# SyncE in the expert phase: two row tiles in one transfer, and the first experts' loads placed in the attention before

## The chip, the cores and the metric

One core of a Trainium2 chip. Its engines are PE (TensorE matmul, with PEld for its weight loads), DVE (VectorE), ACT (ScalarE), POOL (GpSimd) and SP (SyncE, which here only issues transfers); 16 DMA engines move data between HBM and the on-chip memories. Each engine has its own instruction stream, and streams wait for each other by semaphores. The metric is the device time of one execution in microseconds; the kernel before took 1042.72 us (median of three runs, 1036.45 to 1045.15).

## The reference

Two transformer layers over 8 x 256 tokens of width 256, 16 heads. Each layer is a cross attention and a feed-forward; the first layer's feed-forward is a mixture of 64 experts of which each token uses 8:

```python
x = x + attention0(layernorm(x), ctx, ctx)
x = x + experts(layernorm(x))          # below
x = x + attention1(layernorm(x), ctx)  # projections Wq, Wk, Wv, Wo, causal
x = x + blocks(layernorm(x))           # 16 hidden blocks, 4 open per token

def experts(x):                        # 2048 tokens, E = 64, F = 192
    scores = softmax(x @ gate_w.T)
    w, ids = top_k(scores, 8); w = w / w.sum()
    # for each expert e, over the rows of the tokens that chose it:
    h = silu(rows @ w_gate[e].T) * (rows @ w_up[e].T)
    out = h @ w_down[e].T
    return sum over a token's 8 outputs of w * out
```

## The kernel before

It runs in blocks, one after the other: `prepare` (layer norm, bf16 parts of queries and keys), the first attention, the experts, the second attention, `finish`.

**The first attention** (`attention` with the side work `Route`) goes over 16 steps (`STEPS`), half a batch of heads each. SyncE's stream in a step loads the next step's stacked queries and keys (`load_stacks`, L326: 192, 128 and 64 KB, for queries and for keys), writes the maxima rows of the step before (L450), and, in the first eight steps, one blank transfer (`Route.sync`, L851). `Route` takes each finished batch through the second layer norm, the router, the top 8 and the place of each token in its experts' lists. Every expert has a list of `LIST` = 2304 rows of `ROW` = 352 numbers (1408 bytes) in HBM (`k.sorted`): 256 normalised values, 64 weights, and 64 places as 16-bit numbers. GpSimd scatters the rows of a batch into the lists with 16 indirect transfers of 128 rows (L892), 128 in all. The blank transfers zero the first 128 rows of every list, eight experts each.

After the last step `Route` also projects the keys and values of the second attention (`project_keys` on PE, `copy_keys` and `middle_keys` on ScalarE, `rest_keys` and `low_keys` on VectorE, `write_keys` on SyncE, batch by batch, with a ring of four), while VectorE makes the experts' tables (`make_tables`, L1005): experts ordered by their counts, the begin of each row tile in the list (`begins`), which of its rows are valid (`valid`), where invalid rows go (`spare`), and a table for tiles left over (`rest`). PE turns two of these tables with a matmul of a diagonal (L1128, L1131).

**The experts** (L1177) take the 64 experts in order of their counts: 4 of four tiles of 128 rows, 28 of three, 32 of two, 164 tiles. For expert q, SyncE waits for buffers (three of rows, three of weights), reads the expert's number and the begin of each tile from the tables with `value_load`, issues one transfer for each tile (L1275), one for the gate and up weights (L1236), and three for the down weights of expert q-1 (L1240 to L1242). PE turns the rows (L1349), makes gate, mixed and up products (L1367 to L1369, each operand cut into a high and a low part), and the down products (L1383 to L1385) of the expert before. ScalarE rounds weights, rows and hidden values to their high parts, does silu and weighs the outputs; VectorE makes the low parts, the hidden products (L1537, L1541) and the places. GpSimd scatters each tile of outputs (L1321). The order on each engine is fixed in the code. The "rest" branch runs only where an expert has more tiles than its place in the order has; in the profiled execution it is not taken.

Of the kernel before, what the change touches and what calls it, by code (L numbers as in the profile page):

```python
# [7 lines left out]
F32 = mybir.dt.float32  # L8
F32R = mybir.dt.float32r
BF16 = mybir.dt.bfloat16  # L10
# [28 lines left out]
STATIC = sum(KIND_TILES)  # L39
REST = 112  # L40
# [4 lines left out]
ROUTE_RING = 3  # L45

# [638 lines left out]
class Route:  # L685
# [8 lines left out]
    def open(self, nc, k, ctx, sem, ps):  # L694
# [10 lines left out]
        self.spare_i = sb("spare_i", [P, E, MOST], I32)  # L705
        self.reset = sb("reset", [P, 2, E], F32)
# [7 lines left out]
        self.blank = sb("blank", [P, ROW], F32)  # L714
# [38 lines left out]
        self.kinds_ready, self.rest_ready = sem("kinds_ready"), sem("rest_ready")  # L753
        self.wk = sb("wk", [P, DC, DC, P], F32)
# [96 lines left out]
    def sync(self, sp, st):  # L851
        n = 4 * st[0] + st[1]
        if n < 8:
            sp.wait_ge(self.blank_set, 1)
            lists = self.k.sorted.rearrange("(e n) w -> n e w", e=EXPERTS)[0:P, 8 * n:8 * n + 8]
            sp.dma_start(lists, self.blank[:].unsqueeze(1).to_broadcast([P, 8, ROW])).then_inc(self.blanked, 16)

    def sync_last(self, sp):
        for b in range(BATCH):
            self.write_keys(sp, b)  # L860
        for j in range(KEYS):
            sp.wait_ge(self.keys_out[j], 32 * BATCH // KEYS)
        sp.wait_ge(self.blanked, 16 * 8)

    def gpsimd(self, pool):
# [11 lines left out]
        nc.gpsimd.memset(self.reset[:, 1, 0:1], 0.0).then_inc(self.converted, 1)  # L877
        nc.gpsimd.tensor_copy(self.token[:], self.token_i[:]).then_inc(self.converted, 1)
# [30 lines left out]
    def vector(self, dve, st, s, divided):  # L909
# [72 lines left out]
        elif slot == 14:  # L982
# [5 lines left out]
            nc.vector.tensor_scalar(self.idx[:, self.pair(i, u), :], self.top[:], -1.0, float(EXPERTS * LIST + P), ALU.mult, ALU.add).then_inc(self.slots_ready, 1)  # L988
# [16 lines left out]
    def make_tables(self, dve):  # L1005
# [37 lines left out]
        then(nc.vector.tensor_scalar(k.kinds[:], kind_i[0:1], -1.0, float(E - 1), ALU.mult, ALU.add))  # L1043
        then(nc.vector.tensor_copy(picked, kind_n))
        then(nc.vector.tensor_copy(key[0:1], k.kinds[:]))
# [1470 lines left out]
```

## Time and profile before

| | |
|---|---|
| three runs, us | 1042.72, 1036.45, 1045.15 |
| the profiled execution's own time, us | 1037.43 |
| its span, first to last instruction, us | 1035.4 |
| granted TensorE clock, mean | 0.932 |
| busy: PE, DVE, ACT, POOL | 79%, 70%, 58%, 37% |
| DMA, mean over the span | 189 GB/s, 195.90 MB |

The stretches of the execution, by the rows below and the page: `prepare` to about 54 us, the first attention to 242 us, its tables and keys to 302 us, the experts from 302 to about 700 us, then the second attention and the end. How to read it: a timeline row gives start and duration in us, engine, line and instruction, and in brackets how long the engine was idle before it and what ended that. "SPq" is SyncE's queue of transfers; "x2" are two instructions merged into a row. A row of windows gives, for one stretch, the busy time of each engine with its count of instructions, the granted clock, the mean busy share of the DMA engines (packets that overlap can make it more than 1) and the rate in GB/s.

### The profile page before, as it was taken

What the parts mean: (1) busy time and instruction counts of PE and PEld (TensorE: products, weight loads), DVE (VectorE), ACT (ScalarE), POOL (GpSimd) and SP (SyncE); (2) the same over time, 40 slices, a digit from 0 to 9 for tenths busy, and PEclk for the clock granted to TensorE, in tenths of its full rate; (3) what the DMA queues carried; (4) which work ended last, traced back from release to release, by engine and by line L of the source; (5) the groups of instructions that cost most, each with busy time, mean ns of one, the idle gap of its engine ahead of it and who ended that gap; (6) DMA issues with size and microseconds to landing.
All of it is one profiled execution on the core that took longest, in us unless ns stands there. A gap on an engine that the chain in (4) does not pass through costs nothing. (4 is left out here: it accounts for less than half of the span.)

```text
span 1035.4 us, 21260 instructions
## 1 busy us (share of the span) xinstructions
PE 822.8 (79%) x6402; PEld 675.4 (65%) x6421; DVE 724.5 (70%) x2031; ACT 596.9 (58%) x1279; POOL 385.1 (37%) x367
## 2 busy tenths in 40 slices
PE   1167788876548999999998888871688899889998
PEld 1124555444437999988898777861467677668887
DVE  5767788876526787777788888865587876746533
ACT  3435565653226787777787777761155556654343
POOL 4510377677721454444453334340353330021100
PEclk9999888888878999999999999995599999989999
DMA  7799786634666877778787777756778754200001
GB/s 229 203 261 267 243 276 227 202 131 154 218 194 185 244 239 232 231 234 233 236 252 234 220 227 233 229 174 264 211 215 230 221 122 119 87 5 21 1 21 42
DMA packets 112965, 195.90 MB, mean 189 GB/s; under 512 B 18368, under 2 KB 83264, under 8 KB 110544
## 3 DMA queue, kind: packets, MB, share of 16 engines
q1 hardware_dynamic: 96784, 149.93, 50.1%
q0 software_dynamic: 16064, 44.58, 11.6%
q8 instruction: 53, 0.87, 0.4%
q14 instruction: 64, 0.52, 0.2%
HBM read 121.30 MB, written 72.88 MB: 188 GB/s over the span
## 5 line engine op out<-in xcount | busy, mean ns | idle before, releaser
L1321 POOL DMA_INDIRECT expert_outs<-ex_result,ex_places x164 | 166.2, 1013 | 229.8 <-ACT ex_result L1469 197.5
L633 ACT ACTIVATE a_probs<-a_ps 128x512 f32<-128x512 f32 (+1 forms) x256 | 133.0, 539 | 83.1 <-PE a_ps L493 45.6
L892 POOL DMA_INDIRECT expert_rows<-rt_rows,rt_idx x128 | 125.1, 978 | 105.9 <-DVE rt_rows L992 68.4
L1367 PE MATMUL ex_ps<-ex_x_high,ex_gu_high 128*128 128x256 f32 (+2 forms) x384 | 133.0, 346 | 23.1 <-DVE ex_x_low L1529 22.4
L476 PE MATMUL a_ps<-stacked_keys,a_qst 96*128 96x256 bf16 (+1 forms) x512 | 110.8, 288 | 36.6 <-DMA stacked_keys<-k_stack 11.6
L1369 PE MATMUL ex_ps<-ex_x_high,ex_gu_low 128*128 128x256 f32 (+2 forms) x384 | 121.8, 317 | 0.0
L1368 PE MATMUL ex_ps<-ex_x_low,ex_gu_high 128*128 128x256 f32 (+2 forms) x384 | 121.7, 317 | 0.0
L493 PE MATMUL a_ps<-a_qst,stacked_keys 98*128 98x256 bf16 (+1 forms) x512 | 105.0, 276 | 6.2 <-ACT a_probs L633 3.3
L574 DVE TENSOR_REDUCE a_negmax<-a_ps 128x2 f32<-128x512 f32 x128 | 84.7, 685 | 28.8 <-PE a_ps L476 28.2
L571 DVE TENSOR_REDUCE a_blockmax<-a_ps 128x3 f32<-128x384 f32 x128 | 69.9, 552 | 41.0 <-PE a_ps L479 39.6
L1383 PE MATMUL ex_ps<-ex_down_high,ex_hidden_high 128*128 128x256 f32 x328 | 93.2, 284 | 2.3 <-ACT ex_result L1469 2.2
L1367 PEld LDWEIGHTS ex_ps<-ex_x_high,ex_gu_high 128*128 128x128 f32 x384 | 73.7, 192 | 31.3 <-issue 30.3
L1384 PE MATMUL ex_ps<-ex_down_low,ex_hidden_high 128*128 128x256 f32 x328 | 92.7, 283 | 0.0
L1385 PE MATMUL ex_ps<-ex_down_high,ex_hidden_low 128*128 128x256 f32 x328 | 92.5, 282 | 0.0
L476 PEld LDWEIGHTS a_ps<-stacked_keys,a_qst 96*128 96x128 bf16 x512 | 49.5, 106 | 63.3 <-issue 23.6
L1349 PE MATMUL ex_ps<-ident,ex_rows 128*128 128x128 f32 x328 | 54.5, 283 | 26.8 <-DMA ex_rows<-expert_rows 26.5
L1368 PEld LDWEIGHTS ex_ps<-ex_x_low,ex_gu_high 128*128 128x128 f32 x384 | 74.1, 193 | 0.6
L1369 PEld LDWEIGHTS ex_ps<-ex_x_high,ex_gu_low 128*128 128x128 f32 x384 | 73.6, 192 | 1.3
L1462 ACT CAST ex_hidden_high<-ex_hidden 128x512 fp32r<-128x512 f32 (+2 forms) x64 | 47.5, 742 | 45.2 <-DVE ex_hidden L1541 45.2
L1518 DVE TENSOR_TENSOR ex_gu_low<-ex_w_gu,ex_gu_high 128x512 fp32r<-128x512 f32 x64 | 44.3, 693 | 37.3 <-ACT ex_gu_high L1430 36.6
L516 PE MATMUL a_ps<-a_probs,a_v_aug 128*32 128x256 f32 (+1 forms) x1024 | 68.5, 390 | 0.0
L1469 ACT ACTIVATE ex_result<-ex_ps,ex_weight 128x256 f32<-128x256 f32 x164 | 66.9, 468 | 2.7 <-PE ex_ps L1385 1.6
(311 smaller groups left out, 2141.8 us busy)
## 6 DMA issues: line engine op xcount, KB each, us to landing
ex_rows<-expert_rows SPq DMA_DIRECT2D x164, 176.0 KB
ex_w_gu<-in_w_gu_dram SPq DMA_DIRECT2D x64, 384.0 KB
gathered<-expert_outs SPq DMA_DIRECT2D x16, 1024.0 KB, 5.8
expert_rows<-rt_blank SPq DMA_DIRECT2D x8, 1408.0 KB
a_qst<-q_stack SPq DMA_DIRECT2D x32, 192.0 KB, 4.5
stacked_keys<-k_stack SPq DMA_DIRECT2D x32, 192.0 KB, 4.4
ex_w_down<-in_w_down_dram SPq DMA_DIRECT2D x64, 96.0 KB
a_qst<-q_stack SPq DMA_DIRECT2D x32, 128.0 KB, 4.3
```

The costliest lines, as they stand in the source:

```text
L476: last = pe.matmul(bank[:, at:at + keys], qst[0:ROWS, u, s, j * P:(j + 1) * P], kst[0:ROWS, u, s, 0:keys], start=True, stop=True)
L493: last = pe.matmul(bank[:, at:at + SEQ - first], kst[:, u, s, j * P:(j + 1) * P], qst[:, u, s, first:SEQ], start=True, stop=True)
L574: nc.vector.tensor_reduce(negmax[:, u % 2, :, s], ps[:, QK_BANKS[s % 3], :].rearrange("p (j n) -> p j n", j=2), AX.X, ALU.max, negate=True ...
L633: nc.scalar.activation(probs[:, s, 0:cols], ps[:, 2 + s % 2, 0:cols], ACT.Exp, scale=scale).then_inc(exped, 1)
L892: nc.gpsimd.indirect_dma_start(k.sorted, bass.IndirectOffsetOnAxis(ap=self.idx[:, 2 * m + j, s:s + 1], axis=0), self.rows[:, m % ROUTE_RIN ...
L1321: nc.gpsimd.indirect_dma_start(k.outs, bass.IndirectOffsetOnAxis(ap=places[:, t:t + 1], axis=0), result[:, t % R], None).then_inc(placed[t ...
L1367: pe.matmul(bank, high, x_high[:, u, c, 0:tokens], start=(c == 0), stop=False)
L1368: pe.matmul(bank, high, x_low[:, u, c, 0:tokens], start=False, stop=False)
L1369: last = pe.matmul(bank, low, x_high[:, u, c, 0:tokens], start=False, stop=(c == DC - 1))
L1383: pe.matmul(bank, hidden_high[:, u, c, at], down_high[:, u, c, :], start=(c == 0), stop=False)
L1384: pe.matmul(bank, hidden_high[:, u, c, at], down_low[:, u, c, :], start=False, stop=False)
L1385: last = pe.matmul(bank, hidden_low[:, u, c, at], down_high[:, u, c, :], start=False, stop=(c == 1))
```

## The change

Two consecutive tiles of an expert's list now come in one transfer: partition p takes rows 2p and 2p+1 (2816 bytes in a piece). The table that SyncE reads becomes one row of an expert's number and up to two begins, loaded by one instruction without range checks. The blank zone of each list grows from 128 to 256 rows, and the blank transfers with it. Row buffers, weight buffers and their semaphores are made before the first attention (rows share memory with the first attention's queries, gate and up weights with `prepare`'s parts); a fourth weight buffer is added. SyncE loads the weights of the first three experts after the second batch's keys are written, and their rows at the end of its stream in the first attention's block, behind a wait for all scatters. VectorE's table code is replaced, and more key work stands before the rest table. PE makes the rest table's product after all key projections.

```diff
+WIDEST = 2
+SPANS = {t: [(a, min(WIDEST, t - a)) for a in range(0, t, WIDEST)] for t in sorted(set(RANK_TILES))}
+ZONE = P * WIDEST
+AHEAD = 3
+ROWS_RING, WEIGHTS_RING = 3, 4
...
         if n < 8:
             sp.wait_ge(self.blank_set, 1)
-            lists = self.k.sorted.rearrange("(e n) w -> n e w", e=EXPERTS)[0:P, 8 * n:8 * n + 8]
-            sp.dma_start(lists, self.blank[:].unsqueeze(1).to_broadcast([P, 8, ROW])).then_inc(self.blanked, 16)
+            lists = self.k.sorted.rearrange("(e n) w -> e (n w)", e=EXPERTS)[8 * n:8 * n + 8, 0:ZONE * ROW].rearrange("e (p w) -> p e w", p=P)
+            sp.dma_start(lists, self.blank[:].unsqueeze(1).to_broadcast([P, 8, WIDEST * ROW])).then_inc(self.blanked, 16)
...
     def sync_last(self, sp):
-        for b in range(BATCH):
+        k = self.k
+        for b in range(2):
+            self.write_keys(sp, b)
+        sp.wait_ge(self.orders_ready, 1)
+        sp.wait_ge(self.blank_half, 1)
+        for q in range(AHEAD):
+            expert, *_ = load_order(self.nc, sp, k, q)
+            load_gu(sp, k, expert, q, k.gu_in[q])
+            load_down(sp, k, expert, q, k.down_in[q])
+        for b in range(2, BATCH):
             self.write_keys(sp, b)
         for j in range(KEYS):
             sp.wait_ge(self.keys_out[j], 32 * BATCH // KEYS)
+        for done, count in self.attention_done:
+            sp.wait_ge(done, count)
         sp.wait_ge(self.blanked, 16 * 8)
+        for r in range(ROUTE_RING):
+            sp.wait_ge(self.scattered[r], 16 * 2 * TOP_K * len(range(r, BATCH, ROUTE_RING)))
+        for q in range(AHEAD):
+            _, *begins = load_order(self.nc, sp, k, q)
+            load_rows(sp, k, q, begins)
...
-        for j in range(MOST):
-            then(nc.vector.tensor_scalar(tiles, picked, float(-P * j), 0.0, ALU.add, ALU.max))
-            then(nc.vector.scalar_tensor_tensor(k.begins[:, :, j], key[0:1], float(LIST), tiles[0:1], ALU.mult, ALU.add))
-            then(nc.vector.tensor_scalar(k.valid[:, :, j], tiles, self.line[:, 1:2], -1.0, ALU.is_ge, ALU.mult))
-            then(nc.vector.scalar_tensor_tensor(k.spare[:, :, j], tiles, self.line[:, 1:2], self.spare_i[:, :, j], ALU.is_lt, ALU.mult))
+        dve.wait_ge(self.lines_ready, 1)
+        then(nc.vector.tensor_tensor(self.starts[:], picked.unsqueeze(2).to_broadcast([P, E, MOST]), self.below[:], ALU.subtract))
+        then(nc.vector.tensor_scalar(self.starts[:], self.starts[:], 0.0, None, ALU.max))
+        nc.vector.scalar_tensor_tensor(k.orders[:, :, 1:1 + MOST // WIDEST], key[0:1].unsqueeze(2).to_broadcast([1, E, MOST // WIDEST]), float(LIST),
+                                       self.starts[0:1, :, 0:MOST:WIDEST], ALU.mult, ALU.add).then_inc(self.orders_ready, 1)
         self.rest_keys(dve, 2)
+        then(nc.vector.tensor_tensor(self.outside[:], self.starts[:], self.lines[:], ALU.is_lt))
+        then(nc.vector.tensor_scalar(k.valid[:], self.outside[:], -1.0, None, ALU.add))
+        then(nc.vector.tensor_tensor(k.spare[:], self.outside[:], self.spare_i[:], ALU.mult))
+        for b in range(2, 4):
+            self.rest_keys(dve, b + 1)
+            self.low_keys(dve, b)
...
+def load_order(nc, sp, k, q):
+    spans = SPANS[KIND_TILES[q]]
+    _, values = nc.values_load_multi_w_load_instructions(k.orders[0:1, q, 0:1 + len(spans)], [mybir.EngineType.SP])
...
+def load_rows(sp, k, q, begins):
+    for begin, (at, width) in zip(begins, SPANS[KIND_TILES[q]]):
+        sp.dma_start(k.rows[:, q % ROWS_RING, at:at + width].rearrange("p t w -> p (t w)"),
+                     k.sorted[bass.ds(begin, P * width)].rearrange("(p t) w -> p (t w)", p=P)).then_inc(k.lists_in[q % ROWS_RING], 16)
...
                 before = None
-                for q in range(KINDS + 1):
+                for q in range(AHEAD, KINDS + 1):
                     if q < KINDS:
-                        expert = sp.value_load(k.kinds[0:1, q:q + 1], min_val=0, max_val=EXPERTS - 1)
-                        load_rows(q)
+                        expert, *begins = load_order(nc, sp, k, q)
+                        sp.wait_ge(turned, PIECE[q - RR + 1])
+                        sp.wait_ge(marks, q - RR + 1)
+                        load_rows(sp, k, q, begins)
                         wait(sp, gu_cut, 2 * (q - WR + 1))
-                        load_gu(sp, expert, q % WR, gu_in[q % WR])
+                        load_gu(sp, k, expert, q % WR, gu_in[q % WR])
```

GpSimd also gets 14 small operations ahead of its first scatter (tables of row numbers, and the fill of the down weights' unused half, which moves there from the experts' block), and its blank fill is twice as wide.

The order of instructions shows three of these places. SyncE, one expert of two tiles. Before (`kind_table` and `rows_begin` are the tables, `ex_rows` the row buffer, `expert_rows` the lists; an ISA row is a register operation or a range check):

```order
L1280 TENSOR_LOAD kind_table
L1280 ISA x2
L1274 TENSOR_LOAD rows_begin
L1274 ISA x2
L1275 ISA
L1275 DMA ex_rows<-expert_rows 128x352
L1274 TENSOR_LOAD rows_begin
L1274 ISA x2
L1275 ISA
L1275 DMA ex_rows<-expert_rows 128x352
L1236 ISA
L1236 DMA ex_w_gu<-in_w_gu_dram 128x768
```

Of the change:

```order
L1224 TENSOR_LOAD order_table
L1233 ISA
L1233 DMA rows<-expert_rows 128x704
L1238 ISA
L1238 DMA w_gu<-in_w_gu_dram 128x768
```

Three table loads, six checks and two row transfers became one load and one transfer; the four weight transfers stay.

PE, the end of the first attention's block, from the product that turns the first table (`rt_diagonal`). Before:

```order
L1128 MATMUL a_ps<-rt_diagonal,rt_ones_f 128x128
L788 MATMUL a_ps<-ctx_t,rt_wk 128x256 x4
L795 MATMUL a_ps<-rt_wv,ctx_t 128x256 x4
L1131 MATMUL a_ps<-rt_diagonal,rt_ones_f 128x256
L788 MATMUL a_ps<-ctx_t,rt_wk 128x256 x4
```

Of the change, the last rows of that block:

```order
L803 MATMUL a_ps<-ctx_t,rt_wk 128x256 x4
L810 MATMUL a_ps<-rt_wv,ctx_t 128x256 x4
L803 MATMUL a_ps<-ctx_t,rt_wk 128x256 x4
L810 MATMUL a_ps<-rt_wv,ctx_t 128x256 x4
L1182 MATMUL a_ps<-rt_diagonal,rt_ones_f 128x256
```

The product of the rest table stood between the key projections (`rt_wk`, `rt_wv`) of the fourth and the fifth batch; now it is the last.

SyncE, the end of the same block, behind the last batch's keys. Of the change (before, the block ended behind the first of these rows):

```order
L841 DMA k_stack<-rt_key_parts 128x3x512
L1224 TENSOR_LOAD order_table
L1233 ISA
L1233 DMA rows<-expert_rows 128x704
L1233 ISA
L1233 DMA rows<-expert_rows 128x704
L1224 TENSOR_LOAD order_table
```

The rows of three experts, two transfers each, moved from the experts' block to here.

## Rows read from the trace of the kernel before

**Rows 1.** Windows of expert stretches: us, busy us PE, PEld, DVE, ACT, POOL; clock, DMA, GB/s.

```profile
354.60:396.30 41.70, 41.70 (x296) 41.23 (x295) 33.70 (x74) 33.59 (x74) 21.74 (x22) 1.00 0.80 239
...
396.30:527.40 131.10, 124.39 (x840) 117.79 (x840) 102.38 (x221) 101.49 (x220) 61.74 (x60) 1.00 0.79 235
...
527.40:689.60 162.20, 136.63 (x1063) 128.81 (x1061) 134.55 (x309) 125.54 (x281) 64.86 (x65) 0.99 0.77 231
```

**Rows 2.** Waits of SyncE's queue, 303.7 to 690 us: total, times, longest.

```profile
SPq L1274 <- PE ex_ps L1349: 1.4, 5, 0.5
```

**Rows 3.** Timeline of PE, first gate products of four experts: start, duration, instruction, idle before.

```profile
313.73 0.77 PE L1367 MATMUL ex_ps<-ex_x_high,ex_gu_high 128*128 128x512 f32 x1 [2.25 <-DVE ex_x_low L1529]
...
354.62 0.34 PE L1367 MATMUL ex_ps<-ex_x_high,ex_gu_high 128*128 128x384 f32 x1
...
527.43 0.28 PE L1367 MATMUL ex_ps<-ex_x_high,ex_gu_high 128*128 128x256 f32 x1
...
689.60 0.36 PE L1367 MATMUL ex_ps<-ex_x_high,ex_gu_high 128*128 128x256 f32 x1 [0.27 <-DVE ex_x_low L1529]
```

**Rows 4.** Timeline of SyncE's queue, one expert of two tiles.

```profile
564.52 1.46 SPq L1275 DMA_DIRECT2D ex_rows<-expert_rows  x2
...
566.16 0.33 SPq L1236 DMA_DIRECT2D ex_w_gu<-in_w_gu_dram  x1
...
570.13 1.46 SPq L1275 DMA_DIRECT2D ex_rows<-expert_rows  x2
```

**Rows 5.** Windows, one cycle of VectorE with two tiles.

```profile
652.60:657.19 4.59, 4.46 (x37) 4.10 (x35) 4.32 (x10) 3.59 (x9) 1.63 (x2) 1.00 0.74 253
```

**Rows 6.** Timeline and SyncE's waits at the seam before and behind the experts.

```profile
278.14 1.22 PE L1131 MATMUL a_ps<-rt_diagonal,rt_ones_f 128*128 128x256 f32 x2 [11.15 <-DVE rt_diagonal L1075]
...
288.57 0.96 POOL L892 DMA_INDIRECT expert_rows<-rt_rows,rt_idx  x1 [0.30 <-issue]
...
297.49 0.62 SPq L826 DMA_DIRECT2D k_stack<-rt_key_parts  x1
...
SPq L862 <- DMA k_stack<-rt_key_parts: 2.9, 1, 2.9
...
302.11 0.73 POOL L1315 MEMSET ex_w_down<- 64x768 f32 x1 [12.58 <-POOLq L76]
...
309.51 0.90 PE L1349 MATMUL ex_ps<-ident,ex_rows 128*128 128x128 f32 x3 [14.85 <-DMA ex_rows<-expert_rows]
...
698.79 0.96 POOL L1321 DMA_INDIRECT expert_outs<-ex_result,ex_places  x1 [0.30 <-issue]
...
702.47 1.91 SPq L1174 DMA_DIRECT2D gathered<-expert_outs  x4
```

**Rows 7.** Windows of 57.5 to 133.5 us, and the fifth batch's first scatter.

```profile
57.50:133.50 76.00, 57.52 (x456) 33.46 (x456) 55.77 (x162) 38.51 (x84) 11.27 (x12) 0.91 0.89 264
...
208.19 1.23 POOL L892 DMA_INDIRECT expert_rows<-rt_rows,rt_idx  x1 [2.79 <-DVE rt_rows L992]
```

**Rows 8.** Blank transfers, DMA beside them, and PE's waits in the first attention.

```profile
L856 SPq DMA_DIRECT2D expert_rows<-rt_blank x8: 403/435/435, 57.6 to 128.4; - x8
...
73.00:75.00 2.00, 1.89 (x14) 1.29 (x11) 1.73 (x3) 1.33 (x4) 0.00 (x0) 1.00 1.10 221
...
78.00:80.00 2.00, 2.00 (x25) 1.19 (x25) 1.25 (x2) 1.08 (x2) 0.00 (x0) 1.00 1.05 394
...
123.00:137.00 14.00, 10.86 (x93) 7.22 (x92) 11.66 (x41) 8.98 (x21) 10.65 (x12) 0.88 1.03 345
...
68.99 0.61 PE L476 MATMUL a_ps<-stacked_keys,a_qst 96*128 96x256 bf16 x2 [5.53 <-DMA stacked_keys<-k_stack]
...
86.66 0.39 PE L476 MATMUL a_ps<-stacked_keys,a_qst 96*128 96x256 bf16 x2 [1.40 <-DMA stacked_keys<-k_stack]
...
142.10 0.46 PE L493 MATMUL a_ps<-a_qst,stacked_keys 98*128 98x256 bf16 x2 [0.73 <-DMA a_qst<-a_maxrows]
...
PE a_ps L476 <- DMA stacked_keys<-k_stack: 7.4, 3, 5.5
```

More of the change, by code:

```diff
@@ L39 @@
 STATIC = sum(KIND_TILES)
+GROUPS_OF_KINDS = [(4, slice(0, 4)), (3, slice(4, 32)), (2, slice(32, EXPERTS))]
+WIDEST = 2
+SPANS = {t: [(a, min(WIDEST, t - a)) for a in range(0, t, WIDEST)] for t in sorted(set(RANK_TILES))}
+ZONE = P * WIDEST
+AHEAD = 3
+BOUNDED = "the tables hold indices of experts and rows of lists by construction"
 REST = 112
@@ L705, in open @@
         self.spare_i = sb("spare_i", [P, E, MOST], I32)
+        self.line_no = sb("line_no", [P, E, MOST], I32)
+        self.below = sb("below", [P, E, MOST], F32)
+        self.lines = sb("lines", [P, E, MOST], F32)
+        self.starts = sb("starts", [P, E, MOST], F32)
+        self.outside = sb("outside", [P, E, MOST], F32)
         self.reset = sb("reset", [P, 2, E], F32)
@@ L713, in open @@
         self.line = sb("line", [P, 2], F32)
-        self.blank = sb("blank", [P, ROW], F32)
+        self.blank = sb("blank", [P, WIDEST * ROW], F32)
         self.ones_f = sb("ones_f", [P, P], F32)
@@ L877, in gpsimd @@
         nc.gpsimd.memset(self.reset[:, 1, 0:1], 0.0).then_inc(self.converted, 1)
+        nc.gpsimd.memset(k.w_down[0:P - HALF, :, 1, :], 0.0).then_inc(self.blank_half, 1)
+        nc.gpsimd.memset(self.below[:], 0.0).then_inc(self.lined, 1)
+        nc.gpsimd.memset(self.line_no[:], 0).then_inc(self.lined, 1)
+        pool.wait_ge(self.lined, 2)
+        spans = [(kinds, at, width) for tiles, kinds in GROUPS_OF_KINDS for at, width in SPANS[tiles]]
+        for kinds, at, width in spans:
+            count = len(range(*kinds.indices(E)))
+            nc.gpsimd.memset(self.below[:, kinds, at:at + width], float(P * (at + width) - ZONE)).then_inc(self.lined, 1)
+            nc.gpsimd.iota(self.line_no[:, kinds, at:at + width], [[0, count], [-1, width]], base=ZONE,
+                           channel_multiplier=-width).then_inc(self.lined, 1)
+        pool.wait_ge(self.lined, 2 + 2 * len(spans))
+        nc.gpsimd.tensor_copy(self.lines[:], self.line_no[:]).then_inc(self.lines_ready, 1)
         nc.gpsimd.tensor_copy(self.token[:], self.token_i[:]).then_inc(self.converted, 1)
@@ L1075, in make_tables @@
         nc.vector.tensor_scalar(self.diagonal[:, 1, :], k.ident[:], rest_expert, None, ALU.mult).then_inc(self.rest_ready, 1)
-        for b in range(2, BATCH):
+        for b in range(4, BATCH):
             if b + 1 < BATCH:
@@ L1085, in make_tables @@
         then(nc.vector.scalar_tensor_tensor(k.rest[:, 0, :], self.diagonal[0:1, 1, :], float(LIST), self.diagonal[0:1, 0, :], ALU.mult, ALU.add))
+        then(nc.vector.tensor_scalar(k.rest[:, 0, :], k.rest[:, 0, :], float(ZONE - P), None, ALU.add))
         then(nc.vector.tensor_copy(k.rest[:, 1, :], self.diagonal[0:1, 1, :]))
@@ L1128, in tensor_last @@
         pe.matmul(self.ps[:, 0:2 * EXPERTS], self.ones_f[:], self.diagonal[:, 0, :], start=True, stop=True).then_inc(self.turned, 1)
[L1129 removed]
+        for b in range(3, BATCH):
+            self.project_keys(pe, b)
         pe.wait_ge(self.rest_ready, 1)
         pe.matmul(self.ps[:, 0:2 * P], self.ones_f[:], self.diagonal[:].rearrange("p a n -> p (a n)"), start=True, stop=True).then_inc(self.turned, 1)
[L1132 to L1133 removed]
     def scalar_first(self, act):
@@ L1213, in experts @@
         row_places = rows[:, :, :, D + EXPERTS:ROW].bitcast(I16)
-        ROWS_IN = [16 * sum(KIND_TILES[q % RR:q + 1:RR]) for q in range(KINDS)]
+        ROWS_IN = [16 * sum(len(SPANS[t]) for t in KIND_TILES[q % RR:q + 1:RR]) for q in range(KINDS)]
         cleared = sem("cleared")
-        gu_in = [sem(f"gu_in{j}") for j in range(WR)]
-        down_in = [sem(f"down_in{j}") for j in range(WR)]
-        rows_in = [sem(f"rows_in{j}") for j in range(RR)]
+        gu_in, down_in, rows_in = k.gu_in, k.down_in, k.lists_in
+        used.extend(gu_in + down_in + rows_in)
         gu_rounded, gu_cut = sem("gu_rounded"), sem("gu_cut")
```

76 lines of the change are left out of this document (38 added, 38 removed).

## The prediction

> **What bounds the kernel now.** I read the stretches first. Of 1035.4 us the expert phase takes 390, and three of its stretches differ [rows 1]. In 354.6-396.3 us PE is busy 41.70 of 41.70 us: seven experts of three tiles, 5.96 us each, and PE is the bound. In the two stretches behind, no engine is full: PE 124.39 of 131.10 and 136.63 of 162.20, VectorE 134.55 of 162.20, and the DMA engines stand at 0.79 and 0.77, where they reach 1.03 and more in other stretches [rows 8]. Then the waits of SyncE's queue: over the whole phase it waited 1.4 us for the buffers that it fills [rows 2]. A queue that never waits is late: SyncE is the bound there. The starts of the experts' first gate product give the periods [rows 3]: 27 of the 28 experts of three tiles in 527.43 - 354.62 = 172.81 us, 6.40 each; 31 of two tiles in 689.60 - 527.43 = 162.17 us, 5.23 each. SyncE's own cycle for two tiles is 570.13 - 564.52 = 5.61 us [rows 4].
>
> Then the seam before the experts [rows 6]. GpSimd's last scatter of rows is issued at 288.57, SyncE writes the last keys at 297.49 and waits 2.9 us for them, the next block begins at 302.11, PE turns the first rows at 309.51 and the first gate product starts at 313.73 [rows 3].
>
> Last the first attention, where the blank rows are written [rows 8]. The eight blank transfers share one queue with the stack loads of coming steps. PE waited 5.53 us for stacks behind the first and 1.40 us at 86.66; in 123-137 us the DMA engines stand at 1.03 without a gap.
>
> **The change, part by part.** The sum is made against the profiled run, 1037.43 us for a span of 1035.4.
>
> C, the experts. A two-tile expert now costs SyncE three table loads with their checks and six transfers. Of a row group's 1.46 us [rows 4] the two issues are 0.35 each and the next transfer starts 0.53 us after the second's start, so a transfer is 0.53 and a load with its checks 1.46 - 0.35 - 0.53 = 0.58: 6 x 0.53 + 3 x 0.58 = 4.9, the rest of 5.2-5.6 being longer loads. After: one load and five transfers. One load of two values is not in this trace; between 0.58 (as one) and 1.16 (as two) that makes 3.2 to 3.8 us. Below every other engine either way, so the price does not matter.
> The next bound with two tiles is VectorE: in one cycle in which it was not short of data, from one expert's hidden product (L1537) at 652.60 to the next at 657.19, it is busy 4.32 of 4.59 us [rows 5]; PE's 4.46 there contains ends that are modelled and overlap. I take 4.65. The ends: 4.3 (VectorE's busy time alone) and 4.95 (half of what is lost today stays). 31 x (5.23 - 4.65) = 18.0 us gained, 9 to 29. DMA then stands at 0.77 x 5.23 / 4.65 = 0.87, under 1.03.
> With three tiles the bound is PE: 27 x (6.40 - 6.00) = 10.8 us, 7 to 12, as 5.96 is shown. The five periods from 313.73 to 354.62 (four experts of four tiles, one of three) take 40.89 in all; there PE is busy most of the time after its first products, so little is SyncE's: 2.0, 0 to 3. C = 30.8 us gained.
>
> B, the seam. The diagonal product of the rest table moves behind all key projections on PE, so the projections lose their wait of 11.15 us for VectorE's rest table [rows 6]. VectorE loses 16 small operations, gets six of 256 columns, and does four key steps before the rest table. Keys then end near 301.0 - 11.15 = 290, even with SyncE's 12 weight transfers and three loads between them (12 x 0.53 + 3 x 0.58 to 1.16 = 8 to 10 us, beside PE's projections). What is late next is GpSimd: 128 scatters in a row, the last at 288.57 + 0.96, plus a landing of 702.47 - 699.75 = 2.7 us (as after the experts' last scatter) = 292.2. SyncE now waits for that itself, and behind that wait stand its own row loads: three loads and six transfers, 3 x 0.58 + 6 x 0.53 = 4.9 us, to 297.1. The next block follows its end by 302.11 - 301.0 = 1.1: 298.2. The weights are there, and the rows too (issued 3.9 us before the end). From turning to the first product 309.51 to 313.73 = 4.2 us, 1 of it for the weights: take 3.8. First product at 302.0 instead of 313.73: 11.7 us gained, 9 to 13. If keys end later than 292.2, that comes off one for one.
>
> A, the blanks. Each goes from 128 x 8 x 1408 bytes = 1.44 MB to 2.88 MB. At the 394 GB/s of 78-80 us that is 3.7 and then 7.3 us; the stacks of a step are 0.79 MB, at the 221 GB/s of 73-75 us 3.6 us; values add 0.35 per step. A step needs 7.6 us of the queue before and 11.3 after.
> Steps 2, 4 and 9 begin at 68.99, 86.66 and 142.10. Step 2's stacks lie behind blank 0, where PE waits already: +3.7. Steps 2 and 3 take (86.66 - 68.99)/2 = 8.8 each, less than 11.3: +5.0 together. Steps 4 to 8 take (142.10 - 86.66)/5 = 11.1: +1. But once scatters run (180 KB each 1.27 us, 142 GB/s), the last two blanks meet them, and PE already waits 0.73 us for a row of maxima at 142.10 [rows 8]. Their extra 2.88 MB takes nothing if it falls into gaps, and 14 us at the 345 - 142 GB/s that scatters leave; the first batch of scatters ends after 16 of them, so I take 6. A = 15.7, say 16 us lost, 8 to 24.
> The Trainium skill, "DMA: Bandwidth & Descriptors", section "Where 436 GB/s comes from", says that between HBM and SBUF a core's share of the HBM, about 358 GB/s, binds; this trace shows 394 while a blank is under way. An estimate by that page's figure: a blank takes 8.0 us, A is about 21 and the time 5 us more.
> Nothing gives A back: GpSimd scatters without a pause from the fifth batch on, which waited 2.79 us for its rows until 208.19 [rows 7], so it ends as much later as the fifth batch's rows come, and 292.2 becomes 308.
>
> Free: GpSimd's 14 new table operations and the longer blank fill, in a stretch where it is busy 11.27 of 76 us [rows 7]; exposed they would be some 10 us, at the 0.73 of a fill [rows 6]. The fourth weight buffer, the other place of tiles, and VectorE's load without checks behind its last subtraction. The read-back of rest tiles is not run here.
>
> Sum: -30.8 - 11.7 + 16 = -26.5: 1037.4 to 1010.9. The profiled run is 5.3 under the shown median of 1042.72 and about 3 under the middle of all four times; I add 3: **1014 us**.
>
> **The rivals.**
> 1. The blanks stay hidden (larger pieces, gaps between steps): A is 0 to 4. For it: PE waited for stacks only three times, 7.4 us in all [rows 8], none of them after 86.66. Against: two of them are waits with half the bytes in front. 1037.4 - 42.5 + 2 + 3 = 1000 us. Chance 0.18.
> 2. Slower: the doubled blanks become the bound of the whole first half of attention. If 2816-byte pieces to HBM move as slowly as the stacks (200 GB/s), a step needs 14.4 + 4.0 = 18.4 us where the seven from 68.99 to 142.10 take 10.4 each: 8 x 8.0 = 64 us lost, against 42.5 gained: 1037.4 + 21.5 + 3 = 1062. It decides from a blank of about 12 us, 245 GB/s. Against: 394 GB/s with pieces of half that size [rows 8]. Chance 0.05.
> 3. SyncE is late but not the bound; transfers are. Then experts keep their periods, C = 0: 1037.4 - 11.7 + 16 + 1 = 1043, no change. For it: ScalarE's waits are for weights to land. Against: 0.77 of DMA time, and SyncE's 1.4 us of waiting in 390 [rows 2]. Chance 0.07.
> The same page of the Trainium skill, section "Issuing engines are not separate DMA queues", says that the time to initiate a DMA is usually small beside the DMA itself. That is rival 3's rule; here the issues of one expert fill its whole period.
>
> **How the numbers follow.** My forecast has 0.70, ending between 1000 and 1030 (A 8 to 24, C 36 to 24). With rival 1 the range is 996 to 1032; outside it lie rivals 2 and 3 and some tails. About 1% is what a measurement of this kernel tells from no change, so under 1032 is faster: 0.68 + 0.17 = 0.85. Same: rival 3 and my upper tail, 0.09. Slower: 0.06.
>
> **What would show it.** C: periods near 4.65 and 6.0, SyncE's queue waiting long for PE's turned rows, its cycle of transfers near 3.5. B: PE without the 11 us wait, first gate product within 14 us after GpSimd's last scatter. A: blanks of about 7 us at 380-400 GB/s, step 4 starting 8 us later, the fifth batch of scatters starting near 224 instead of 208. Wrong if that batch starts near 208 (rival 1) or beyond 240 (rival 2), or if two-tile experts stay above 5.1 us with SyncE waiting (rival 3).

## The result, and the profile after

Over the runs of the first comparison the changed kernel takes 1011.6 us (1007.61 to 1013.1) where the kernel before takes 1039.74 (four runs of each); the ratio is 0.972 (95% interval 0.966 to 0.978). The profiled execution of after took 1007.61 us for a span of 1005.8, that of before 1037.43 for 1035.4. The rows below are of these two, and the 29.6 us between the spans are what has to be found.

The experts first. First gate products on PE's timeline of after, in the form of [rows 3] (the first expert, the first of the long run of three tiles, the first and the last of two tiles):

```profile
319.98 0.76 PE L1421 MATMUL ex_ps<-ex_x_high,ex_gu_high 128*128 128x512 f32 x1 [1.54 <-ACT ex_gu_high L1485]
...
359.83 0.34 PE L1421 MATMUL ex_ps<-ex_x_high,ex_gu_high 128*128 128x384 f32 x1
...
520.51 0.28 PE L1421 MATMUL ex_ps<-ex_x_high,ex_gu_high 128*128 128x256 f32 x1
...
662.03 0.36 PE L1421 MATMUL ex_ps<-ex_x_high,ex_gu_high 128*128 128x256 f32 x1 [0.34 <-DVE ex_x_low L1584]
```

27 experts of three tiles take 520.51 - 359.83 = 160.68 us, 5.95 each (172.81 before); 31 of two tiles 141.52 us, 4.57 each (162.17 before); the five periods ahead of them 39.85 (40.89). Together 342.05 us instead of 375.87: **33.8 us gained**.

Windows of these stretches in after, in the form of [rows 1], the third one cycle with two tiles; and the waits of SyncE's queue from 285 to 665 us, in the form of [rows 2]:

```profile
359.83:520.51 160.68, 160.68 (x1135) 158.97 (x1134) 134.72 (x294) 134.34 (x296) 82.43 (x82) 1.00 0.80 254
529.29:662.03 132.74, 123.12 (x989) 118.26 (x987) 120.80 (x290) 113.81 (x261) 56.27 (x59) 1.00 0.80 253
616.05:620.65 4.60, 4.27 (x35) 4.09 (x35) 4.16 (x11) 3.93 (x10) 1.93 (x3) 1.00 0.84 256
```

```profile
SPq L1233 <- PE ex_ps L1403: 66.6, 35, 4.9
SPq L1337 <- DVE ex_marked L1565: 25.9, 34, 1.4
```

With three tiles PE is busy without a gap. With two tiles no engine is: PE is busy 4.27, VectorE 4.16, ScalarE 3.93 of 4.60 us. SyncE, which waited 1.4 us in the whole phase, now waits 92: it is early everywhere.

Next the first attention and the seam. PE's timeline at the three steps named in [rows 8]; a window of the blanks' stretch and one of 4 us within it; PE's waits for stacks from 57 to 160 us; GpSimd's fifth batch and its last scatter:

```profile
71.34 0.61 PE L484 MATMUL a_ps<-stacked_keys,rows 96*128 96x256 bf16 x2 [8.10 <-DMA stacked_keys<-k_stack]
...
93.30 0.39 PE L484 MATMUL a_ps<-stacked_keys,rows 96*128 96x256 bf16 x2 [2.77 <-DMA stacked_keys<-k_stack]
...
156.15 0.61 PE L501 MATMUL a_ps<-rows,stacked_keys 98*128 98x256 bf16 x2
```

```profile
57.50:133.50 76.00, 50.90 (x398) 28.44 (x398) 49.87 (x140) 32.00 (x70) 9.68 (x24) 0.91 1.03 353
74.00:78.00 4.00, 4.00 (x21) 2.85 (x20) 3.03 (x5) 3.01 (x6) 0.00 (x0) 1.00 1.04 418
```

```profile
PE a_ps L484 <- DMA stacked_keys<-k_stack: 27.7, 7, 8.1
```

```profile
222.48 1.23 POOL L935 DMA_INDIRECT expert_rows<-rt_rows,rt_idx  x1 [2.79 <-DVE rt_rows L1035]
...
303.29 0.96 POOL L935 DMA_INDIRECT expert_rows<-rt_rows,rt_idx  x1 [0.30 <-issue]
```

Where the DMA engines stood at 0.89 and 264 GB/s in the same 76 us [rows 7], they now stand at 1.03 and 353; PE waits 27.7 us for stacks instead of 7.4. The fifth batch of scatters starts 14.3 us later (208.19 before) and the last scatter 14.7 later (288.57): **14.7 us lost**.

The seam in after: on the timeline SyncE's last key transfer, its rows for the first and the third expert and PE's first turning; then SyncE's waits for keys (three, in ns, with the start of the first and the last), and what the long one waited for; then two windows:

```profile
304.50 0.93 SPq L841 DMA_DIRECT2D k_stack<-rt_key_parts  x1
...
311.13 0.91 SPq L1233 DMA_DIRECT2D rows<-expert_rows  x2
...
314.65 0.85 SPq L1233 DMA_DIRECT2D rows<-expert_rows  x2
...
316.50 0.45 PE L1403 MATMUL ex_ps<-ident,rows 128*128 128x128 f32 x1 [20.96 <-PEq L84]
```

```profile
L891 SPq EVENT_SEMAPHORE  x3: 28/28/4431, 305.7 to 310.2; - x3
```

```profile
SPq L891 <- DMA k_stack<-rt_key_parts: 4.4, 1, 4.4
```

```profile
295.00:300.00 5.00, 0.54 (x3) 0.14 (x1) 1.25 (x2) 1.75 (x4) 3.78 (x5) 1.00 1.07 391
300.00:305.00 5.00, 0.00 (x0) 0.00 (x0) 4.15 (x11) 1.95 (x4) 3.34 (x4) 0.50 1.07 394
```

From the last scatter to the first gate product it is 319.98 - 303.29 = 16.7 us, before 313.73 - 288.57 = 25.2: **8.5 us gained**. SyncE's waits end at 310.2 with the keys; behind that the trace shows no wait for the scatters. The DMA engines are full from 295 to 305 us, 1.07 at 391 and 394 GB/s, and at 0.88 from there to 310. Behind the experts the rest takes 343.8 us instead of 345.8, which no part of the change touches. The sum, -33.8 + 14.7 - 8.5 - 2.0 = -29.6, is the difference of the spans.

### The profile page after: what moved, and what is told of

Its sections match the earlier page's. It is cut to its first block and busy times, and to the rows that moved or that the text cites. A ratio compares the mean times of both kernels' runs of the same rounds, so it can differ in the third digit from the quotient of the medians.

```text
span 1005.8 us, 20339 instructions
## 1 busy us (share of the span) xinstructions
PE 810.0 (81%) x6421; PEld 669.1 (67%) x6421; DVE 717.0 (71%) x2022; ACT 591.6 (59%) x1279; POOL 384.8 (38%) x380
## 5 line engine op out<-in xcount | busy, mean ns | idle before, releaser
L1375 POOL DMA_INDIRECT expert_outs<-ex_result,ex_places x164 | 162.1, 989 | 192.6 <-ACT ex_result L1523 108.8
L1421 PE MATMUL ex_ps<-ex_x_high,ex_gu_high 128*128 128x256 f32 (+2 forms) x384 | 131.1, 341 | 11.7 <-DVE ex_x_low L1584 10.1
L484 PE MATMUL a_ps<-stacked_keys,rows 96*128 96x256 bf16 x256 | 58.1, 318 | 39.5 <-DMA stacked_keys<-k_stack 27.7
L1403 PE MATMUL ex_ps<-ident,rows 128*128 128x128 f32 x328 | 52.5, 277 | 21.0 <-PEq L84 21.0
L1584 DVE TENSOR_TENSOR ex_x_low<-ex_ps,ex_x_high 128x512 fp32r<-128x512 f32 x96 | 58.8, 613 | 10.4 <-ACT ex_x_high L1494 4.2
L484 PEld LDWEIGHTS a_ps<-stacked_keys,rows 96*128 96x128 bf16 x256 | 23.9, 111 | 63.2 <-DMA stacked_keys<-k_stack 31.8
L2376 DVE TENSOR_TENSOR ff_hidden_low<-ff_hidden_full,ff_hidden_high 128x512 fp32r<-128x512 f32 x32 | 23.3, 727 | 59.5 <-ACT ff_hidden_high L2339 59.3
```

The lines of the kernel that those rows point to most:

```text
L484: last = pe.matmul(bank[:, at:at + keys], qst[0:ROWS, u, s, j * P:(j + 1) * P], kst[0:ROWS, u, s, 0:keys], start=True, stop=True)
L1375: nc.gpsimd.indirect_dma_start(k.outs, bass.IndirectOffsetOnAxis(ap=places[:, t:t + 1], axis=0), result[:, t % R], None).then_inc(placed[t ...
L1421: pe.matmul(bank, high, x_high[:, u, c, 0:tokens], start=(c == 0), stop=False)
```

## The experiments

Times are medians; every ratio is to the kernel before on the same chip, and the changed kernel's own is 0.972. The kernel before took 1035.0 to 1039.7 us on the chips used, so times of different runs compare to some 5 us only, and small differences are read from the rows.

**1. The range checks alone.** The kernel before, and nothing else changed:

```diff
-begin = sp.value_load(k.begins[0:1, q, j:j + 1], min_val=0, max_val=EXPERTS * LIST - P)
+begin = nc.values_load(k.begins[0:1, q, j:j + 1], [SP], min_val=0, max_val=..., skip_runtime_bounds_check_because=...)
 (and the same for the expert's number)
```

> The kernel before, with SyncE's table loads of the experts without their range checks; the number of loads and of transfers stays. Theory 1 (what filled SyncE's period was the number of loads, their checks being a small part): a load still takes 0.45 to 0.55 us instead of 0.58, two-tile experts 4.9 to 5.2 us instead of 5.23, SyncE still hardly waits, time 1025 to 1037 us. Rival (the checks were the larger part, 0.3 us or more of a load): two-tile experts reach 4.6 and three-tile ones 5.96, SyncE waits tens of us for PE's turned rows, and the time is 1004 to 1012 us, without any of the rest of the change.

1005.14 us, 0.967 (0.961 to 0.973): no slower than the whole change. First to last gate product take 342.29 us, against 342.05 of the change and 375.87 of before. SyncE's timeline of this run, in the form of [rows 4], its wait for turned rows, and the instructions of the row loads, of before (550 to 690 us), of this run, and of the changed kernel's one load (numbers are shortest, median and longest in ns, first and last start):

```profile
565.96 1.17 SPq L1275 DMA_DIRECT2D ex_rows<-expert_rows  x2
567.32 0.33 SPq L1236 DMA_DIRECT2D ex_w_gu<-in_w_gu_dram  x1
...
570.19 1.20 SPq L1275 DMA_DIRECT2D ex_rows<-expert_rows  x2
```

```profile
SPq L1274 <- PE ex_ps L1349: 10.1, 17, 1.3
```

```profile
L1274 SPq TENSOR_LOAD <-rows_begin x50: 264/268/373, 553.5 to 681.6; - x50
L1274 SPq FUSED_REGOPS  x50: 147/147/154, 553.8 to 681.9; - x50
L1274 SPq SEQ_ASSERT  x50: 18/18/18, 554.0 to 682.1; - x50
```

```profile
L1274 SPq TENSOR_LOAD <-rows_begin x50: 265/273/477, 532.8 to 645.5; - x50
```

```profile
L1224 SPq TENSOR_LOAD <-order_table x25: 468/656/1188, 534.2 to 644.1; - x25
```

SyncE's cycle before was 5.07 to 5.61 us over 29 cycles of two tiles, with a median of 5.34; the 5.61 of [rows 4], which the prediction took, is the longest. It falls to 570.19 - 565.96 = 4.23 us, below the 4.60 that the others need, so it starts to wait. Theory 1 falls, and the rival holds but for the length of that wait, 10.1 us where it expected tens. The number of bytes, of transfers and of loads is that of before here: SyncE's own instruction time was the bound, which is also what the prediction's third rival denied.

**2. One tile in a transfer.** In the changed kernel, so with blanks of 128 rows too:

```diff
-WIDEST = 2
+WIDEST = 1
```

> The changed kernel with transfers of one tile again (and so with blanks of 128 rows), but with its one unchecked table load for each expert, the loads ahead and the new order at the end of the first attention. Theory 1 (SyncE's issue time was the bound, and less of it would have done): two tiles cost SyncE six transfers of 0.53 and one load of about 0.7, 3.9 us, still below VectorE's 4.6; the periods stay 4.60 us with two tiles and 5.96 with three, SyncE still waits tens of us for PE's turned rows, the blanks cost what they did before the change, and the time is 997 us (992 to 1003). Rival (merging the transfers is what freed the experts, by fewer transfers in flight or larger pieces): two-tile experts at 5.0 us or more, three-tile ones near 6.2, time 1012 to 1020.

1000.35 us, 0.967 (0.963 to 0.972). Periods are 4.60 and 5.96, first to last gate product 342.72 us, SyncE waits 45.3 us for turned rows; GpSimd's fifth batch starts at 206.35. With the checks gone, merging two tiles gives the experts nothing. Without its blanks the last scatter comes at 286.74, 16.6 us earlier than in the change, but the first gate product at 309.25, 10.7 earlier: 5.8 us go at the seam, 3.9 of them behind the first row transfer (296.50 here, 311.13 in the change), where twelve row transfers and not six stand ahead of the block.

**3. Three weight buffers.**

```diff
-wait(sp, gu_cut, 2 * (q - WR + 1))
+wait(sp, gu_cut, 2 * (q - WR + 2))
...
-wait(sp, down_cut, q - WR)
+wait(sp, down_cut, q - WR + 1)
```

> The changed kernel, with SyncE waiting as if there were three weight buffers instead of four. Theory 1 (the fourth buffer does nothing for the periods): 4.60 and 5.96 us as in the changed kernel, time within 4 us of it. Rival (the fourth buffer, not SyncE's time, freed the experts): two-tile experts at 4.9 us or more, three-tile ones at 6.2 or more, time 1018 to 1030.

1008.81 us, 0.972 (0.966 to 0.979; two runs), periods 4.60 and 5.96: the fourth buffer does nothing for them.

**4. What bounds two tiles now: a longer VectorE.** In the changed kernel, behind each expert's last subtraction:

```diff
+nc.vector.memset(extra[:], 0.0)
```

> The changed kernel with one more VectorE operation for each expert, a fill of 128x512 behind its last subtraction, about 0.35 us (it computes nothing that is used). Theory 1 (VectorE bounds the experts of two tiles): their period rises by the operation's length, from 4.60 to 4.9 or more, 31 of them by 10 us; those of three tiles stay at 5.96, since PE bounds them and VectorE is busy 134.7 of 160.7 us there. Rival (a chain through PE and ScalarE bounds them, and VectorE's idle 0.44 us of 4.60 is room): two-tile periods stay at 4.60 to 4.7.

Periods of 4.64, time 1010.47, 0.974 (0.967 to 0.981; two runs). VectorE's timeline of this run, and windows over 26 periods of this run and of the changed kernel:

```profile
614.11 0.48 DVE L1608 MEMSET ex_extra<- 128x512 f32 x1
```

```profile
537.77:658.44 120.67, 110.67 (x884) 106.14 (x885) 114.52 (x287) 102.08 (x235) 50.07 (x53) 1.00 0.80 257
```

```profile
537.89:657.43 119.54, 110.59 (x885) 106.08 (x885) 108.86 (x261) 102.09 (x235) 50.05 (x53) 1.00 0.82 258
```

VectorE is busy 0.22 us more for each of 26 experts by the windows (rows of one engine overlap, so the fill's 0.48 do not all count), and the period grows by 0.04: it had room. The rival holds: VectorE is not the bound. A loop through several engines is the candidate that is left. ScalarE's and then VectorE's timeline of the changed kernel over one such loop:

```profile
612.14 0.62 ACT L1516 CAST ex_hidden_high<-ex_hidden 128x512 fp32r<-128x512 f32 x1 [0.62 <-DVE ex_hidden L1596]
612.66 0.83 ACT L1523 ACTIVATE ex_result<-ex_ps,ex_weight 128x256 f32<-128x256 f32 x2
613.39 0.62 ACT L1484 CAST ex_gu_high<-w_gu 128x512 fp32r<-128x512 f32 x1
...
614.48 0.59 ACT L1494 CAST ex_x_high<-ex_ps 128x512 fp32r<-128x512 f32 x1
```

```profile
615.10 0.69 DVE L1584 TENSOR_TENSOR ex_x_low<-ex_ps,ex_x_high 128x512 fp32r<-128x512 f32 x1
...
616.28 0.42 DVE L1596 TENSOR_TENSOR ex_hidden<-ex_act_g,ex_ps 128x256 f32<-128x256 f32 x1
```

In these rows ScalarE waits 0.62 us for the hidden product, works without a pause until the rounded rows at 615.07, VectorE takes them at 615.10 and has the next hidden product at 616.70, 4.6 us after ScalarE began on the last one.

**5. The loop cut.** In the changed kernel, for experts of two tiles:

```diff
 round_x(q + 1, 1)
+if q - 2 in late:
+    weigh(q - 2)
 round_down(q)
 round_hidden(q)
-if q > 0:
+if q > 0 and q - 1 not in late:
     weigh(q - 1)
```

> The changed kernel, but for the experts of two tiles ScalarE weighs an expert's outputs half a cycle later, ahead of rounding the down weights, where it waits 0.62 us for the hidden product, instead of behind rounding the hidden values. Theory (the 4.60 us are a loop: ScalarE 2.95 us from rounding the hidden values over weighing and the gate weights to the rounded rows, then VectorE 1.6 us to the hidden product): 0.83 us leave the loop, VectorE's busy time of 4.16 to 4.2 becomes the bound, periods 4.2 to 4.35, 31 of them 8 to 12 us less, time 1001 us (998 to 1005). Rival (VectorE is the bound already): periods stay at 4.55 to 4.60, time 1009 to 1013.

998.28 us, 0.966 (0.960 to 0.971), periods of 4.17 us, first to last gate product 330.88 us: 11.2 less than the change. The theory holds: work taken off the loop shortens the period, though by 0.43 us and not by all of the 0.83. Window of its two-tile experts:

```profile
529.87:650.84 120.97, 120.83 (x989) 118.37 (x988) 115.53 (x291) 113.90 (x261) 61.54 (x58) 1.00 0.88 277
```

Whether PE, busy throughout by its modelled ends, or VectorE, 115.53 of 120.97, is the bound at 4.17 stays open.

**6. The blanks' bytes alone.** The kernel before with a second blank transfer in each of the eight steps:

```diff
-lists = ...[0:P, 8 * n:8 * n + 8]
-sp.dma_start(lists, self.blank[:]...)
+for at in (0, LIST - P):
+    lists = ...[at:at + P, 8 * n:8 * n + 8]
+    sp.dma_start(lists, self.blank[:]...)
```

> The kernel before, with a second blank transfer of the same size in each of steps 1 to 8, to the last 128 rows of the same lists (which nothing reads). Only the bytes of the blanks double. Theory 1: fifth batch of scatters near 222 us instead of 208, time 1054 us (1048 to 1060). Rival (blank bytes are hidden, and the first attention of the changed kernel is late for another reason): 1038 to 1044 us, fifth batch near 208.

1058.55 us, 1.024 (1.018 to 1.030). GpSimd's fifth batch and last scatter:

```profile
226.54 1.23 POOL L893 DMA_INDIRECT expert_rows<-rt_rows,rt_idx  x1 [2.79 <-DVE rt_rows L993]
...
306.88 0.96 POOL L893 DMA_INDIRECT expert_rows<-rt_rows,rt_idx  x1 [0.30 <-issue]
```

Both are 18.3 us later than before: theory 1 holds. The same bytes cost 4 us more than in the change; here they go in two transfers for one and in pieces of 1408 bytes for 2816, and which of the two costs it was not tried.

**7. The same bytes in half portions.** In the changed kernel:

```diff
-if n < 8:
+if n < 16:
...
-    lists = ...[8 * n:8 * n + 8, 0:ZONE * ROW]...
+    lists = ...[4 * n:4 * n + 4, 0:ZONE * ROW]...
```

> Sixteen blank transfers of four lists each, one with every step of the first attention, instead of eight of eight lists. Steps 1 to 8 carry the same bytes of blanks as in the kernel before. Theory 1: the fifth batch of scatters starts near 208 us as before the change, the second half hides, time 998 us (993 to 1005). Rival (another reason than the blanks): fifth batch at 218 us or later, time 1008 to 1015.

997.38 us, 0.961 (0.954 to 0.967). Fifth batch and last scatter:

```profile
212.88 1.22 POOL L935 DMA_INDIRECT expert_rows<-rt_rows,rt_idx  x1 [3.67 <-DVE rt_rows L1035]
...
294.74 0.96 POOL L935 DMA_INDIRECT expert_rows<-rt_rows,rt_idx  x1 [0.30 <-issue]
```

4.7 and 6.2 us late instead of 14.3 and 14.7, not near 0 as expected; the time is where theory 1 put it. 23 MB hide better where each step gets 1.44.

**8. The blanks in the later steps.** In the changed kernel:

```diff
-n = 4 * st[0] + st[1]
-if n < 8:
+n = 4 * st[0] + st[1] - 8
+if 0 <= n < 8:
```

> The eight blank transfers go with steps 9 to 16 of the first attention instead of steps 1 to 8; everything else is the changed kernel. Theory 1 (the doubled blanks stand ahead of the stacks and fill the DMA engines where they are full already): the fifth batch of scatters starts between 203 and 210 us instead of 222.48, and the time is 997 us (990 to 1003), since the DMA engines are at 0.4 to 0.8 in the later steps and have room for 2.88 MB a step. Rival (the first attention is late for another reason: its queries lie in other memory, GpSimd has 14 more operations before its first scatter): the fifth batch stays at 218 us or later and the time within 4 us of 1011.6. Third way (the bytes cost the same wherever they are moved, since GpSimd's scatters then meet them): the fifth batch is early, but the last scatter is near 303 us again, time 1008 to 1014.

1008.35 us, 0.974 (0.969 to 0.978). The fifth batch starts at 215.85 and the last scatter at 298.44; the window of the later steps shows why:

```profile
156.00:219.00 63.00, 41.91 (x320) 24.29 (x313) 42.19 (x145) 26.79 (x59) 33.77 (x35) 0.78 1.02 380
```

The room is not in those steps: with the blanks their DMA engines are full too. None of the three ways had both numbers right; the third, that the scatters then meet the blanks, is nearest, with about two thirds of the cost. Of the 4.9 us by which the last scatter comes earlier than in the change, only 1.0 reaches the first gate product (318.98): SyncE waits for the keys there too, 4.0 us.

**9. The PE wait at the seam put back.** In the changed kernel the rest table's product stands between the projections again, behind the fifth batch's (before the change it stood behind the fourth's):

```diff
-for b in range(3, BATCH):
+for b in range(3, 5):
     self.project_keys(pe, b)
 pe.wait_ge(self.rest_ready, 1)
 pe.matmul(...)
+for b in range(5, BATCH):
+    self.project_keys(pe, b)
```

> The changed kernel with one move of its seam undone: PE makes the rest table's product between the key projections of the fifth and sixth batch again, so that it waits for VectorE's rest table there. Theory (PE's wait was the price at the seam, and only some 3 us of it are covered by GpSimd's scatters and the keys' own ring): PE waits about 8 to 10 us until 292.6, the last keys leave 3 to 6 us later than at 304.5, the first gate product is at 323 to 326 us instead of 319.98, the time 1015 to 1018 us. Rival (the wait lies under the scatters and under the landing of the keys): first gate product at 319 to 321 us, time within 2 us of the changed kernel's.

1011.87 us, 0.980 (0.974 to 0.987). PE's and SyncE's timeline at this seam:

```profile
291.19 1.22 PE L1182 MATMUL a_ps<-rt_diagonal,rt_ones_f 128*128 128x256 f32 x2 [8.07 <-DVE rt_diagonal L1124]
...
319.98 0.77 PE L1423 MATMUL ex_ps<-ex_x_high,ex_gu_high 128*128 128x512 f32 x1 [1.55 <-ACT ex_gu_high L1487]
```

```profile
306.85 0.50 SPq L841 DMA_DIRECT2D k_stack<-rt_key_parts  x1
...
311.11 8.35 SPq L1235 DMA_DIRECT2D rows<-expert_rows  x8
```

PE waits 8.07 us again, the last keys leave 2.4 us later, and the first gate product is at 319.98 as in the changed kernel. Against the last scatter (301.55 here) the wait costs 1.7 us. By these rows the rival holds, and moving the product gained little; the ratios, 0.980 and 0.972 with intervals that overlap, do not decide it.

**10. Weights behind the keys.** In the changed kernel the loop over the first experts' weights stands behind all keys:

```diff
-for b in range(2):
+for b in range(BATCH):
     self.write_keys(sp, b)
 ...
 for q in range(AHEAD):
     ...
-for b in range(2, BATCH):
-    self.write_keys(sp, b)
```

> The changed kernel, with the weights of the first three experts loaded behind the keys of all batches instead of behind the second batch's. Theory (in the changed kernel the 12 weight transfers hold up the keys of the third and fourth batch until 291.8 us, the copies of the last batches wait for those to land, and so the last keys, not the scatters, end the block): the last key transfer is issued before 300 us instead of at 304.5, SyncE's first row load follows the last scatter (issued at 303.3) by about 4 us and starts near 307.5 instead of 311.1, the first gate product near 316.4 instead of 319.98, the time 1008 us (1005 to 1011). Rival (keys are late because the DMA engines are full at 1.07 from 295 to 305 us, whatever the order of the same bytes): first row load between 310 and 313 us, time 1010 to 1014.

1012.53 us, 0.976 (0.971 to 0.981). SyncE's timeline:

```profile
303.37 1.26 SPq L841 DMA_DIRECT2D k_stack<-rt_key_parts  x1
...
307.62 0.39 SPq L1236 DMA_DIRECT2D w_gu<-in_w_gu_dram  x1
...
317.01 8.30 SPq L1231 DMA_DIRECT2D rows<-expert_rows  x8
```

Both ways missed. The profiled execution took 1019.05 us, 6.5 above the median, and its last scatter is 1.7 us later than in the changed kernel (304.97). Its last keys left at 303.37 instead of 304.50, so against that scatter 2.8 us earlier. But the twelve weight transfers took 8 us, and from the last keys to the first rows it is 13.6 us instead of 6.6. Only the second way's time came out, for a reason it did not name.

**11 and 12. Towards a better kernel.** With one tile in a transfer, only the first expert's rows are loaded at the seam, ahead of the wait for keys, and the second and third expert's in the experts' block; then the same with edit 5.

```diff
-for j in range(KEYS):
-    sp.wait_ge(self.keys_out[j], 32 * BATCH // KEYS)
 ...
-for q in range(AHEAD):
-    _, *begins = load_order(self.nc, sp, k, q)
-    load_rows(sp, k, q, begins)
+_, *begins = load_order(self.nc, sp, k, 0)
+load_rows(sp, k, 0, begins)
+for j in range(KEYS):
+    sp.wait_ge(self.keys_out[j], 32 * BATCH // KEYS)
...
+for q in range(1, AHEAD):                       # in the experts' block
+    _, *begins = load_order(nc, sp, k, q)
+    load_rows(sp, k, q, begins)
```

> Transfers of one tile, as in the run with one tile, and at the seam SyncE loads the rows of the first expert alone, behind the scatters but ahead of its wait for the last keys; the rows of the second and third expert follow in the experts' block. Theory: of the 13.3 us that 16 row transfers took SyncE from 296.5 us (12 of them for the first three experts) 7 leave the path, and the wait for the keys no longer stands ahead of the rows: first gate product near 301 us (300 to 304) instead of 309.25, time 992 us (988 to 997). Rival (the second and third expert are then late, since their rows and three loads come behind the block's start): the first two periods grow from 8.2 and 8.9 us by what was saved, time 997 to 1002.

> Both of the other two edits together: transfers of one tile, the shorter seam, and ScalarE's later weighing. Theory: the gains add, 992 - 10 = 982 us (977 to 988). Rival (with one tile in a transfer SyncE, at 6 x 0.53 + 0.7 = 3.9 us for an expert, or the DMA engines at 0.82 x 4.6 / 4.25 = 0.89, hold the two-tile periods at 4.45 or more): 986 to 991.

995.29 us, 0.960 (0.956 to 0.965), and 988.92 us, 0.955 (0.950 to 0.960): both beat the change and the kernel before. In the first, the first gate product came at 305.07 and not at 301: the last scatter was 2.1 us later than in experiment 2 (288.83), and SyncE waited 2.0 us for it to land. Counted from that scatter it took 16.2 us instead of 22.5. In the second the two-tile periods are 4.16 but for a few, one of them 6.17 near the end, and ScalarE waited 2.0 us for gate weights to land there: theory and rival each in part.

## Why the prediction was right, and where it was not

The time, 1011.6 for 1014, and the sum on the profiled execution, -29.8 for -26.5, came out near. The steps less evenly: C gained 3.0 us more than forecast and B 3.2 less, and that these two cancel is luck. A cost 1.3 us less, and the 2.0 us behind the experts were not in the sum; their cause is open.

**C, the experts: -33.8 for -30.8.** Three tiles gained 12.1 (10.8 foreseen, 7 to 12), two tiles 20.7 (18.0), four tiles 1.0 (2.0). That SyncE was the bound, and that the exact price of its new load would not matter, is shown by experiments 1 to 3. Taking the checks away is enough for all of it, though, where the prediction took checks, halved transfers and fewer loads together; whether the latter would do with the checks kept was not run. **The step that failed is the next bound.** The prediction read VectorE's 4.32 us busy in a cycle of 4.59 [rows 5] as VectorE's bound and took 4.65. The number fits by luck, the reason does not: that cycle was already the loop through ScalarE and VectorE that experiments 4 and 5 show. Its length is the same, and so is ScalarE's wait for the hidden product in it, before the change:

```profile
653.50 0.62 ACT L1462 CAST ex_hidden_high<-ex_hidden 128x512 fp32r<-128x512 f32 x1 [0.62 <-DVE ex_hidden L1541]
```

VectorE was busy for 0.91 of the loop in experiment 4's window of the changed kernel and still was not its bound. SyncE's waits (92 us) came as said.

The Trainium skill's "DMA: Bandwidth & Descriptors", section "Issuing engines are not separate DMA queues", holds that starting a DMA is usually short beside the DMA. That does not make SyncE's time free here: in experiment 1, with the same transfers, 33.6 us went with the checks that stand ahead of their starts.

**B, the seam: -8.5 for -11.7.** The failed step is which of SyncE's waits ends last. The prediction took the last scatter, which lands after 2.7 us, and let the keys end before it, near 290 (about 305 with A's delay), with the weights moved beside PE's projections; keys that end later it counted "one for one". They did: SyncE's last wait is for keys and ends at 310.2, 6.9 us after the last scatter was issued and not 3.6: the 3.3 that are missing. Key buffers came free late, beside DMA engines at 1.07 from 295 to 305 us. ScalarE, which fills them, waited for earlier keys to land:

```profile
297.82 0.58 ACT L818 CAST rt_key_parts<-a_ps 128x512 bf16<-128x512 f32 x1 [8.48 <-DMA k_stack<-rt_key_parts]
```

With the weights behind the keys (experiment 10) ScalarE has no such wait, and the last keys leave 2.8 us earlier against the last scatter; so the weights ahead of the keys are a part of it, and how much the other bytes add stays open. From SyncE's last wait it went as worked out: rows issued in 5.3 us (4.9), the block 1.0 later (1.1), the first product 3.5 after the first turning (3.8). And the 11.15 us wait of PE, named as the source of the gain, was not it (experiment 9): the gain is 8.1 us between block start and first product (302.11 to 313.73 before, 316.50 to 319.98 after), from rows and weights that are there, and keys that end earlier against the scatters, less the row loads that now stand ahead of the block.

**A, the blanks: +14.7 for +16.** Step by step: 2.35 at step 2 (3.7), 4.3 in steps 2 and 3 (5.0), 7.4 up to step 9 (1 and 6). Experiments 6 and 7 show that it is the blanks' bytes, and that it matters how many fall into a step. That nothing gives it back held: fifth batch 222.48 (224), last scatter later by the same. Rivals 1 and 2 fall with it, rival 3 with experiment 1. The stretch of 74 to 78 us shows 418 GB/s. The Trainium skill's "DMA: Bandwidth & Descriptors", section "Where 436 GB/s comes from", gives 358 between HBM and SBUF; this trace is above that. The Trainium skill's "Perfetto Trace Analysis", section "Roofline", ties 358 to two cores at work and lets one alone reach about 435, with which this trace agrees.

Of the change's parts the unchecked load paid by itself (experiment 1); merged transfers paid nothing in the experts once the checks were gone, and at most 5.8 us at the seam (experiment 2), the moved product about 1.7 us by the rows of experiment 9, and the wider blanks that the merging needs cost 14.7. The loads ahead were not run alone; that they pay is read from the seam's rows.

## What to carry to other kernels

An engine that only issues has a budget too: add up its table loads, range checks and transfers per period, and take the checks away first where the values are in range by construction, since that costs no memory, no bytes and no new layout. A change that widens a buffer for the sake of one phase should be priced where the buffer is filled; here a third of what was gained went there. And before naming the next bound, see whether the busy engine also waits: lengthen it a little, and if the period stays, look for the loop.

## What the runs showed that was not expected

- A range check costs SyncE more than its rows say. Recorded are 147 and 18 ns for each load; without the checks, two row transfers with one load between them take some 1.19 us instead of 1.46, 0.27 less, and the shortest cycle, with three loads, fell from 5.07 to 4.25 us (from one load of gate weights to the next), again 0.27 for each. What fills the other 0.1 us is not in the rows.
- A table load's time grows with the values it reads: 0.27 us for one, 0.66 for two and 0.69 for three (medians, the last in experiment 2); single loads of two run from 0.47 to 1.19.
- From issue to landing a key transfer took 5.8 us at the seam of after, beside DMA engines that were full for much of it, and 2.6 before (medians of eight).
